# A last layer split into a gather part and a scatter part, with the dense groups moved out of two earlier stages

### Which function is being tuned?

```python
e = (edge_feat @ We1 + be1) @ We2 + be2          # edge_feat: [25000, 16]
msg = relu(e + node_feat[src])
pooled = segment_sum(msg, dst, num_segments=50000)
h = (1.0 + eps) * node_feat + pooled
h = relu(bn(h @ Wm1 + bm1, g1, b1, m1, v1)) @ Wm2 + bm2
out = layernorm(x + bn(h, g2, b2, m2, v2))       # x is node_feat
```

### Which lines change?

The guests of `attention` and `gat_combine` are gone; their PE, ACT, POOL and SP programs keep the stage's own work in plain order. `gcn` hosts 49 dense groups as before, now rows 0 to 25,087. The last stage is now two. `last_gather` gathers the source rows and stores them to the `messages` table, turns the edge features and stores them to a free table, and hosts the dense groups of the rows from 25,088 on (49 of 512). `gin` then loads both by plain DMA and does the rest, with the scatter. The classes and functions left unused are deleted. Unchanged stages of `gin` are not shown.

```diff
-TAIL_FIRST, TAIL_SECOND = 25 * 512, 49 * 256
+TAIL_FIRST = 49 * 512
...
-        tail = TailInPsum(kit, k, ctx, "att", psum[2:7], 0, TAIL_FIRST)
...
             def _(pool):
-                def add_own(*some):
-                    def duty():
-                        for n in some:
-                            at = slice(n * W, (n + 1) * W)
-                            pool.wait_ge(act_out, 1)
-                            pool.wait_ge(flowed, 1)
-                            nc.gpsimd.tensor_tensor(peak[:, at], peak[:, at], own[:, at], ALU.add).then_inc(with_own, 1)
-                    return duty
-
-                tail.prepare(pool)
-                hosted(tail, [(2, tail.invert_on_pool(pool))],
-                       {(16, 0): [add_own(0, 1)], (17, 0): [add_own(2, 3)], (18, 0): [add_own(4, 5)], (19, 0): [add_own(6)]})
+                pool.wait_ge(act_out, 1)
+                pool.wait_ge(flowed, 1)
+                for n in range(M // 4):
...
-
-                hosted(tail, [(1, tail.turn(pe)), (2, tail.project(pe)), (1, tail.hidden(pe))],
-                       {(4, 0): [turn_scores], (5, 2): [scan], (8, 0): [scan], (12, 0): [scan], (14, 1): [scan],
-                        (17, 0): [weigh(0)], (17, 2): [weigh(1)], (18, 1): [weigh(2)], (18, 2): [weigh(3)],
-                        (19, 2): [weigh(4)], (20, 2): [weigh(5)], (21, 2): [weigh(6)]})
+                for n in range(M // 4):
+                    pe.wait_ge(factors, n + 1)
+                    need(pe, out_took, n - 1)
+                    for j in range(4):
+                        t = 4 * n + j
+                        ins = nc.tensor.matmul(psum[n % 2][:, j * CHUNKS * H:(j + 1) * CHUNKS * H],
+                                               score[:, t * T:(t + 1) * T], k.head_w[:, :], start=True, stop=True)
+                    ins.then_inc(out_mul, 1)
 
...
-        tail = Tail(kit, k, ctx, "gbt", B[4:8], TAIL_FIRST, TAIL_FIRST + TAIL_SECOND, 2)
...
-                steps(pool, k.NG, LAG, lambda at: rounds(at, [(3, tail.scale_on_pool(pool)), (4, scale_out)]))
+                steps(pool, k.NG, LAG, lambda at: rounds(at, [(4, scale_out)]))
...
-                    (0, load), (0, tail.load(sp)), (4, tail.store(sp, out)), (LAG, store)]))
-                tail.finish(sp)
+                    (0, load), (LAG, store)]))
...
-                    (1, tail.turn(pe)), (2, tail.project(pe)), (3, product), (1, tail.hidden(pe)), (1, turn_d), (1, turn_v)]))
+                    (3, product), (1, turn_d), (1, turn_v)]))
...
-                    (1, tail.copy_x(act)), (3, spread), (1, tail.relu(act, 0)), (1, tail.relu(act, 1)), (1, copy_own),
-                    (2, tail.spread(act))]))
+                    (1, copy_own), (3, spread)]))
 
...
-                    (1, weigh), (2, tail.add(dve)), (4, scale), (1, total), (2, tail.invert(dve))]))
+                    (1, weigh), (4, scale), (1, total)]))
...
-        tail = Tail(kit, k, ctx, "gct", B[2:6], TAIL_FIRST + TAIL_SECOND, k.N, G)
+        tail = Tail(kit, k, ctx, "gct", B[2:6], 0, TAIL_FIRST, G)
...
+def turned_rows(k, g):
+
+    return k.tab[1][bass.ds(g * (A_EDGE * G), A_EDGE * G), :].rearrange("(a j) d -> a (j d)", j=G)
+
+
+def last_gather(kit, k, edge_attr, out, E):
 
     nc = kit.nc
-    LAG = 5
-    name = "gi"
...
+        XS = [kit.sb(f"lg_XS{b}", [T, W], F32, ctx) for b in range(2)]
+        B = [ctx.enter_context(nc.psum_tensor(f"lg_bank{i}", [T, 512], F32)) for i in range(5)]
+        src_g = Gather(kit, ctx, "lg_src", k.srcp_i, k.tab[3], XS)
+        tail = Tail(kit, k, ctx, "lgt", B[0:4], TAIL_FIRST, k.N, G)
+        EA, EAT = pair("EA", (T, G, A)), pair("EAT", (A, W))
+        ea_last = kit.sb("lg_ea_last", [T, G, A], F32, ctx)
+        e_clear, e_last, e_turned, eat = (kit.sem(f"lg_{n}") for n in "e_clear e_last e_turned eat".split())
+        stored, e_in, eat_out = ([kit.sem(f"lg_{n}{b}") for b in range(2)] for n in ("stored", "e_in", "eat_out"))
...
+                steps(pool, k.NG, LAG, lambda at: rounds(at, [
+                    (1, src_g.fed_stage(pool, lambda g, h, b: [(stored[b], h * 16)]))]))
 
             @block.sync
             def _(sp):
+                def store(g, h, b):
+                    src_g.wait(sp, h, b)
+                    sp.dma_start(edge_rows(k.messages, g, 0), tiles(XS[b])).then_inc(stored[b], 16)
+
...
+                def store_e(g, h, b):
+                    sp.wait_ge(eat, g + 1)
+                    sp.dma_start(turned_rows(k, g), EAT[b][:, :]).then_inc(eat_out[b], 16)
 
                 steps(sp, k.NG, LAG, lambda at: rounds(at, [
-                    (0, load_e), (0, src_g.feed(sp)), (2, load_x), (4, load_places)]))
+                    (0, src_g.feed(sp)), (0, tail.load(sp)), (0, load_e), (2, store), (2, store_e), (4, tail.store(sp, out))]))
+                for b in range(2):
+                    sp.wait_ge(stored[b], 16 * ((k.NG - b + 1) // 2))
+                    sp.wait_ge(eat_out[b], 16 * ((k.NG - b + 1) // 2))
+                tail.finish(sp)
 
...
+                steps(pe, k.NG, LAG, lambda at: rounds(at, [
+                    (1, tail.turn(pe)), (2, tail.project(pe)), (1, turn_e), (1, tail.hidden(pe))]))
+
+            @block.scalar
+            def _(act):
+                def turned_e(g, h, b):
+                    if not (isinstance(h, int) and h <= 0):
+                        act.wait_ge(eat_out[b], h * 16)
+                    act.wait_ge(e_turned, g + 1)
+                    nc.scalar.activation(EAT[b][:, :], B[4][0:A, :], ACT.Copy).then_inc(eat, 1)
+
+                steps(act, k.NG, LAG, lambda at: rounds(at, [
+                    (1, tail.copy_x(act)), (2, tail.spread(act)), (1, turned_e), (1, tail.relu(act, 0)), (1, tail.relu(act, 1))]))
+
+            @block.vector
+            def _(dve):
+                nc.vector.memset(ea_last[:, :, :], 0.0).then_inc(e_clear, 1)
+                steps(dve, k.NG, LAG, lambda at: rounds(at, [(2, tail.add(dve)), (3, tail.scale(dve))]))
...
+                steps(pool, k.NG, LAG, lambda at: rounds(at, [(LAG, put_rows)]))
...
+                def load_e(g, h, b):
+                    need(sp, m_sum, g - 1)
+                    sp.dma_start(EAT[b][:, :], turned_rows(k, g)).then_inc(e_in[b], 16)
+
+                def load_s(g, h, b):
+                    need(sp, m_sum, g - 1)
+                    sp.dma_start(tiles(XS[b]), edge_rows(k.messages, g, 0)).then_inc(s_in[b], 16)
+
...
+                steps(sp, k.NG, LAG, lambda at: rounds(at, [
+                    (1, load_e), (1, load_s), (2, load_x), (4, load_places)]))
...
-                    src_g.wait(pe, h, b)
-                    pe.wait_ge(eat, g + 1)
+                    pe.wait_ge(s_in[b], (h + 1) * 16)
+                    pe.wait_ge(e_in[b], (h + 1) * 16)
                     need(pe, ms, g)
...
                 steps(pe, k.NG, LAG, lambda at: rounds(at, [
-                    (3, turn_x), (4, hidden), (3, message), (4, project), (1, turn_e)]))
...
-                    (4, relu_hidden(0, MA, ma_mul, ma)), (3, copy_x), (2, turned_e), (4, relu_hidden(1, MB, mb_mul, mb)),
+                    (4, relu_hidden(0, MA, ma_mul, ma)), (3, copy_x), (4, relu_hidden(1, MB, mb_mul, mb)),
                     (3, relu_message), (4, spread)]))
...
             kit.end_phase()
-            attention(kit, k, M, out)
+            attention(kit, k, M)
             kit.end_phase()
-            gat_combine(kit, k, out)
+            gat_combine(kit, k)
             kit.end_phase()
         gcn(kit, k, out)
         kit.end_phase()
-        gin(kit, k, edge_attr, out, E)
+        last_gather(kit, k, edge_attr, out, E)
+        kit.end_phase()
+        gin(kit, k, out)
 
 
 _DATA = ("x", "src", "dst", "edge_attr_16", "edge_type_3")

```

More of the change, by code:

```diff
@@ L35 @@
 SLOTS = 224
-TAIL_FIRST, TAIL_SECOND = 25 * 512, 49 * 256
+TAIL_FIRST = 49 * 512
+A_EDGE = 16
 def steps(eng, groups, lag, body):
@@ L1377, in rstd @@
         return self.norm.rstd[b][:, :].rearrange("p (j a) -> p j a", a=1).to_broadcast([T, self.n, D])
[L1380 to L1457, removed]
@@ L1460, in hosted @@
[L1460 to L1468, removed]
 def two_streams(eng, n1, n2, lag, body):
@@ L1776, in _, with attention @@
                     (3, take), (2, subtract), (3, select([0, 1])), (1, flow_back), (3, select([2, 3]))]))
-def attention(kit, k, M, out):
+def attention(kit, k, M):
     nc = kit.nc
@@ L1805, in attention @@
         with nc.Block() as block:
-            @block.sync
-            def _(sp):
-                hosted(tail, [(0, tail.load(sp)), (3, tail.store(sp, out))], {})
-                tail.finish(sp)
             @block.gpsimd
             def _(pool):
-                def add_own(*some):
-                    def duty():
-                        for n in some:
-                            at = slice(n * W, (n + 1) * W)
-                            pool.wait_ge(act_out, 1)
-                            pool.wait_ge(flowed, 1)
```

(176 more changed lines are left out.)

2 lines of the change are left out of this document (removed).

### What does the profiler show before the change?

How to read it: one execution, slowest core, us unless ns; L and a number is a source line. 1 busy time by engine, 2 the same in 40 slices (tenths; PEclk the granted TensorE clock), 3 DMA queues, 4 the chain that set the end, 5 groups by cost and what they waited for, 6 DMA issues and landing times. The chain is left out here.

```text
span 2831.1 us, 62629 instructions
## 1 busy us (share of the span) xinstructions
PE 2274.0 (80%) x12841; PEld 1721.1 (61%) x12927; DVE 1969.9 (70%) x5149; ACT 1836.3 (65%) x7126; POOL 1706.6 (60%) x1802
## 2 busy tenths in 40 slices
PE   1599999999995656699977878897888869788886
PEld 1276666676664656455555678885666646555554
DVE  6689999999996888699975445554777823333333
ACT  0389999999994666555546657665777734444443
POOL 1177677677774777577724322225666557777776
PEclk9599999999997999799988999999999978898888
DMA  1078888888885777455521268885666622222221
GB/s 35 16 225 270 263 267 261 264 270 260 268 270 164 202 197 201 124 147 147 148 63 65 72 176 228 227 226 156 203 203 199 196 63 69 72 70 72 69 72 54
DMA packets 586428, 463.77 MB, mean 164 GB/s; under 512 B 104785, under 2 KB 482760, under 8 KB 586330
## 3 DMA queue, kind: packets, MB, share of 16 engines
q1 hardware_dynamic: 541992, 375.11, 43.5%
q0 software_dynamic: 43904, 87.26, 11.8%
q10 hardware_dynamic: 462, 0.60, 0.1%
HBM read 233.76 MB, written 231.34 MB: 164 GB/s over the span
## 5 line engine op out<-in xcount | busy, mean ns | idle before, releaser
L962 POOL DMA_INDIRECT dn_XD<-x,dn_ends x196 | 192.6, 983 | 156.5 <-DMA x_own<-dn_XD 106.9
L840 POOL DMA_INDIRECT gi_XS<-tab,gi_src_now x196 | 206.3, 1052 | 102.8 <-issue 58.5
L822 POOL DMA_INDIRECT gc_XS<-tab,gc_src_now x196 | 202.4, 1033 | 102.2 <-PE gc_bank L759 60.8
L962 POOL DMA_INDIRECT dn_XS<-x,dn_ends x196 | 203.4, 1038 | 98.5 <-DMA dn_ends<-ends_i 52.0
L1041 PE MATMUL dn_bank<-pair_mix,dn_YT 128*128 128x256 f32 x784 | 197.0, 395 | 60.4 <-DVE dn_YT L1146 60.4
L2165 POOL DMA_INDIRECT out<-gi_OUT,gi_now x196 | 207.2, 1057 | 59.7 <-issue 59.1
L877 ACT ACTIVATE dn_sp_square<-dn_Y 128x128 f32<-128x128 f32 x784 | 230.5, 303 | 2.0 <-DVE dn_Y L1177 1.8
L822 POOL DMA_INDIRECT s_XS<-tab,s_src_now x196 | 191.4, 977 | 56.2 <-issue 45.1
L822 POOL DMA_INDIRECT ga_XS<-tab,ga_src_now x196 | 186.2, 950 | 62.1 <-issue 56.7
L1041 PEld LDWEIGHTS dn_bank<-pair_mix,dn_YT 128*128 128x128 f32 x784 | 142.0, 191 | 98.6 <-DVE dn_YT L1146 83.1
L857 DVE TENSOR_TENSOR_SCAN gi_AG<-same,gi_AG,gi_MS 128x512 f32<-128x512 f32 (+1 forms) x48 | 61.7, 1285 | 199.8 <-ACT gi_MS L2262 199.8
(11 more groups left out here) (426 smaller groups left out, 8003.1 us busy)
## 6 DMA issues: line engine op xcount, KB each, us to landing
dn_X<-x SPq DMA_DIRECT2D x98, 256.0 KB
tab<-dn_X1R SPq DMA_DIRECT2D x98, 256.0 KB
tab<-dn_H1R SPq DMA_DIRECT2D x98, 256.0 KB
tab<-dn_X2R SPq DMA_DIRECT2D x98, 256.0 KB
tab<-dn_X3R SPq DMA_DIRECT2D x98, 256.0 KB
x_own<-dn_XD SPq DMA_DIRECT2D x98, 128.0 KB
tab<-dn_HR SPq DMA_DIRECT2D x98, 128.0 KB
s_XD<-tab SPq DMA_DIRECT2D x49, 256.0 KB
```

What stands on the lines that cost most here:

```text
L822: pool.indirect_dma_start(self.bufs[b][:, j * T:(j + 1) * T], None, self.table, bass.IndirectOffsetOnAxis(ap=self.now[b][:, j:j + 1], axis ...
L840: pool.indirect_dma_start(self.bufs[b][:, j * T:(j + 1) * T], None, self.table, bass.IndirectOffsetOnAxis(ap=self.now[b][:, j:j + 1], axis ...
L962: pool.indirect_dma_start(buf[b][:, j * T:(j + 1) * T], None, x, bass.IndirectOffsetOnAxis(ap=ends[b][:, j, which:which + 1], axis=0)).the ...
```

### How long did it take before?

| what | value |
|---|---|
| time, median of 3 | 2843.73 us (2841.14 to 2843.75) |
| the profiled execution | 2832.77 us, span 2831.1 us |
| PE busy | 2274.0 us, 80% |
| DVE busy | 1969.9 us, 70% |
| ACT busy | 1836.3 us, 65% |
| POOL busy | 1706.6 us, 60% |
| mean granted clock | 0.931 |
| moved by DMA | 463.77 MB, 164 GB/s |

### What did the forecast say?

Both parts of the split last stage were taken to run at the chains of engines other than GpSimd: 725 us replace 569 (+156), less 68 in attention and 82 in combination, +6 us in sum; predicted 2850 us, range 2785 to 2905.

### What happened to the run time?

New time over old: 1.062, so slower.

The changed kernel takes 3021.45 us, median of 4 runs (3005.25 to 3025.8), beside 2842.43 us for the old one (2839.63 to 2843.75): 1.062 times as long, interval 1.058 to 1.066. Forecast were 2850 us, with a range from 2785 to 2905.

A forecast was written before the change was run, and what follows sets the result against it.

The forecast's parts named there:

- a loop over ScalarE, VectorE and TensorE: Scatter part: squares, relus, message relu, scan, own rows, add, squares take 7.35 us a group, 388 us with filling and draining.
- the stages that lost their dense groups: Attention and combination: without the guests, attention loses 68 us and combination 82 us.
- a fuller clock: Scatter part: higher granted TensorE clock removes the 1.0 to 1.4 us wait for TensorE seen in the old last stage.
- 4.1 us a group: Combination: without the guest's matrix instructions and transfers, a group takes about 4.1 us in place of 5.8, saving 82 us.
- The third layer: Third layer: its dense groups stay 49, so no change in time.
- the 337 forecast: Gather part: ScalarE relu, projection, add, squares, relu loop of about 6.6 us a group, 337 us with filling.
- The case for "not slower": Both parts: TensorE at full clock, 6.0 and 6.6 us a group, some 55 us less, 2795 us; faster 0.41, same 0.11.
- "slower": Whole kernel: the changed kernel takes longer than the old one, sum +6 us; chance 0.48.

### Why was the prediction wrong?

**The main cause: the scatter part ran in a serial loop that the forecast did not have.** In the changed kernel the load of a group's own rows stands in the sync engine's queue behind two loads that the change added, and those wait until the last message product has freed their buffers. TensorE turns the own rows first thing in the next group. So load (issue at 2706.45, rows used at 2709.96), hidden layer, message and the next issue follow one another, 10.8 us in the group of these times and 11.3 on average. Between 2500 and 2900 us the queue waited 310.4 us for that message product. With nothing changed but the own-row load put ahead of the two others, the kernel fell from 3021.45 to 2865.28 us (by the ratios to the old kernel beside each, 5.0% or 143 us of the 6.2% that it was slower) and a group from 11.3 to 8.56; with the two loads made a step later instead, to 2863.61 us. The scatters and the traffic are the same in all three kernels, so neither of them is the cause.

**The step that failed.** The forecast counted the scatter part at 7.35 us a group, 388 us in all, from a loop over ScalarE, VectorE and TensorE. It gave the loads no place in that loop, as if each were issued well ahead of its use, though the diff puts two that wait for the message product at the head of the queue. The part took 591 us, 203 more than forecast, which is more than the whole miss of 171 us (3021.45 less 2850); the stages that lost their dense groups took some 57 us back. Of the 4.0 us a group by which the part missed (11.3 for 7.35), 2.8 are this loop and 1.2 the wait of the next paragraph.

**A wait was put down to the clock and was not the clock's.** At the end of the old kernel's last stage, where the gathers are over, there are 1.0 to 1.4 us in which ScalarE waited for the message product, and the forecast let a fuller clock remove it. But there the clock had been full already, as the window of that message stage in the old kernel shows:

```profile
core 0: us, PE busy (x) PEld busy (x) DVE busy (x) ACT busy (x) POOL busy (x), PEclk, DMA share, GB/s
2798.50:2803.00 4.50, 4.50 (x25) 3.12 (x24) 0.80 (x3) 3.06 (x9) 3.47 (x4) 1.00 0.15 48
```

So this trace could have told it before any run. With the own rows loaded first the clock was at 1.00 in the message stage too, and the wait still 1.40 us. The cause was that products of 16 and of 128 rows take turns there, one every 0.41 us (2799.03, 2799.45, 2799.86 us in the old kernel), against one every 0.22 us in the projection, where all have 128. With the own rows first and the edge features in one product of 512 columns the wait went from 38.2 to 3.8 us in the same 250 us, a group took 7.37 us and the kernel 2800.25 us, 1.1% less than the old one. So the loop of the forecast can run at the 7.35 us forecast, but only with two edits that the kernel forecast did not have, and with the wait gone for another reason than the one given. That the two figures agree to 0.02 us is luck.

**The clock is a consequence.** The granted clock was 0.81 in the changed scatter part and 0.97 once TensorE did not wait for the own rows. With the queue order kept and TensorE given idle work during the wait it was 0.99, and the kernel took 2951.23 us: by the ratios 58 us less than the changed kernel, where the order of the loads gave 143. The Trainium skill, "TensorE: Matmul & The Clock Gate", section "HAM oscillation — how this bites in real kernels", tells of a kernel whose waits for DMA drop TensorE to its lower clock, 1.2 in place of 2.4 GHz. This trace agrees in kind: 0.52 in the projection of the group shown below, in a loop in which TensorE waits for the own rows once a group, 1.55 us there.

**Right in direction, too small: the stages that lost their dense groups.** Attention lost 80 us (68 forecast) and the combination 127 (82). The combination was taken at 4.1 us a group, and ran at 3.1: 150.9 us from its first to its last output, over 48. The forecast gives no working for 4.1; the figures beside it, 257 us of TensorE and 15 of 40 instructions gone, leave 3.3 us a group. Its window shows a DMA share of 1.02 at 298 GB/s, so its transfers are busy throughout; that they are what it now runs at is likely, and was not tried. The third layer stayed, as forecast.

**The gather part** took 355 us, 18 over the 337 forecast. TensorE waited 87.5 us there between 2100 and 2400 us for the load of the dense rows. In the same stretch the sync engine's queue waited 116.3 us for gathers to land, and it issues that load behind this wait. Whether another order would help was not tried.

**The case for "not slower"** was TensorE at full clock and both parts near 6.0 and 6.6 us a group, put at 55 us less; from 6.6 and 7.35 us, over 49 groups, it is 66. Neither part came to that: the gather part took 6.9 us a group (330.6 us from its first to its last `lgt_Y`, over 48), and the scatter part takes 7.37 even with both edits. And that "slower" was the likeliest outcome of the forecast is no proof of its account: 5.0 of the 6.2% came from a loop that it did not have.

### What carries over to other kernels?

When a stage gets its input by loads in place of gathers, look at the queue that issues them as at an engine: one load that waits for a late buffer holds every load behind it, and with two buffers and a reader two steps behind, that wait is for the newest work there is. Put loads whose buffers are free early ahead of those that wait, or issue the waiting ones a step later. And before a wait for TensorE is put down to its clock, compare the time from one of its products to the next with that of like ones at the same granted clock.

### What did the runs show of the hardware?

- In these traces a weight load does not run under a product with another number of rows. These are two stretches of the changed kernel, the message stage and the projection of one group:

```profile
core 0: us, PE busy (x) PEld busy (x) DVE busy (x) ACT busy (x) POOL busy (x), PEclk, DMA share, GB/s
2701.70:2704.90 3.20, 3.20 (x17) 2.35 (x17) 0.17 (x1) 1.22 (x3) 2.15 (x3) 1.00 0.05 16
2704.90:2708.40 3.50, 3.50 (x18) 3.23 (x16) 2.04 (x2) 0.69 (x1) 1.78 (x2) 0.52 0.50 145
```

The message stage is at full clock and its eight products take 3.2 us; in the kernel with the own rows loaded first the projection's eight, also at 1.00, take 1.8. In that kernel's timeline the weight load of each message product starts with the product, while in the projection it runs under the one before:

```profile
2604.42 0.29 PEld L2168 LDWEIGHTS gi_bank<-gi_EAT,we 16*128 16x128 f32 x2
2604.42 0.48 PE L2168 MATMUL gi_bank<-gi_EAT,we 16*128 16x128 f32 x2
...
2605.16 0.39 PE L2190 MATMUL gi_bank<-wm,gi_MA 128*128 128x128 f32 x2
2605.27 0.30 PEld L2191 LDWEIGHTS gi_bank<-wm,gi_MB 128*128 128x128 f32 x2
```

The Trainium skill, "TensorEngine Tiling (Array Packing)", section "Key Properties", says that changing the tiling mode drains TensorE. The measured 0.41 against 0.22 us a product agrees with that, though no run here shows that the 16 rows are such a mode.

- The clock changes within a group. Between 2704.9 and 2708.4 us it was at 0.52 although TensorE had been busy since 2699.4; before that it had waited 1.55 us for the own rows. With the edge features in one product and the wait for the own rows kept, the clock was lower still, 0.76 in place of 0.81 between 2500 and 2750 us, and the edit saved 25 us; with the wait gone it saved 64.
